# Four transformer layers on 8 cores: key-value tasks begun between the halves of the own keys, and attention 4 reordered

## The diff under test

The loads of `ct` and `kv_w` alternate by half. The first halves of tasks 0 and 1 are multiplied between the two halves of the own keys (`between`), their second halves after it. The task of batch 3, formerly `END_TASK`, is the fourth task in the sort, and the tasks' PSUM banks change (task 2 now in bank 7, task 3 in bank 4). In `retain` the second head's scaling moves from ScalarE to VectorE, the head mask product goes ahead of the second half of the `wg` product, the centred residual takes the place of filler products, and the second half of the shift product goes behind the transposes of `yn`. The column means of `w_out` move from `retain` to `attend2`.

```diff
@@ -39,9 +39,9 @@
 
 
 
-TASKS = [(0, 1, True), (1, 1, True), (2, 1, True), (4, 1, False), (3, 1, True), (5, 1, False), (6, 2, False)]
-TASK_BANKS = [0, 1, 0, 4, 1, 0, 1]
-SORT_TASKS, GAP_TASK, END_TASK = [0, 1, 2], 3, 4
+TASKS = [(0, 1, True), (1, 1, True), (2, 1, True), (3, 1, True), (4, 1, False), (5, 1, False), (6, 2, False)]
+TASK_BANKS = [0, 1, 7, 4, 0, 1, 0]
+FIRST_TASKS, SORT_TASKS, GAP_TASK = [0, 1], [0, 1, 2, 3], 4
 TASKS_AFTER = [[5], [6]]
 
 
@@ -101,7 +101,7 @@
 WARM_START = 6
 WARM_TURN = [0, 0, 2, 0, 1, 1, 0, 1]
 WARM_TURNED = [1, 0, 1, 0, 1, 0, 0, 1]
-WARM_QUERIES, WARM_WEIGHTS, WARM_GROUP_NORM = 1, 2, 2
+WARM_QUERIES, WARM_WEIGHTS = 1, 2
 
 
 
@@ -408,7 +409,6 @@
             sp.dma_start(attn0_w[:, 0, :, :].rearrange("p k d -> p (k d)"), attn0_in[:, 0:K * D]).then_inc(ld_a0, 16)
             for k in range(K):
                 sp.dma_start(ct[:, k, :], ctx_t[k * P:(k + 1) * P, :]).then_inc(ld_ct[k], 16)
-            for k in range(K):
                 sp.dma_start(kv_w[:, k, :], kv_in[:, k * 2 * D:(k + 1) * 2 * D]).then_inc(ld_kv[k], 16)
             sp.dma_start(cn[:, :, 0:D], ctx_n.rearrange("b p d -> p b d")).then_inc(ld_cn, 16)
             sp.dma_start(attn0_w[:, 1, :, :].rearrange("p k d -> p (k d)"), attn0_in[:, K * D:2 * K * D]).then_inc(ld_wo, 16)
@@ -545,11 +545,13 @@
                     last = pe.matmul(dst, source(k), w(k), start=k == 0, stop=k == K - 1)
                 return last
 
-            def own_products(dst, weights, moving, steps, ready=()):
+            def own_products(dst, weights, moving, steps, ready=(), between=()):
 
 
                 for k in range(steps):
                     if k:
+                        for j in between:
+                            keys_values(j, steps=[0])
                         for signal in ready:
                             pe.wait_ge(*signal)
                     for i in range(2):
@@ -558,10 +560,10 @@
                                              start=i == 0 and k == 0, stop=i == 1 and k == steps - 1)
                 return last
 
-            def own_keys(bank, ready=()):
+            def own_keys(bank, ready=(), between=()):
 
                 return own_products(lambda rows: ps[rows, bank, 0:P], lambda k, c: qd[:, k, c],
-                                    lambda k, b: ct[:, k, keys(b)], K, ready)
+                                    lambda k, b: ct[:, k, keys(b)], K, ready, between)
 
             def own_context(bank, width):
 
@@ -583,13 +585,12 @@
             def keys_values(j, steps=range(K)):
 
                 b, n, values = TASKS[j]
-                if j == 0:
-                    pe.wait_ge(b1_ready, 1)
-                if j == 1:
-                    pe.wait_ge(b1_ready, 3)
+                if TASK_BANKS[j] in [bank for bank, _ in B1_BANKS] and TASK_BANKS[j] not in TASK_BANKS[:j]:
+                    pe.wait_ge(b1_ready, [bank for bank, _ in B1_BANKS].index(TASK_BANKS[j]) + 1)
                 if TASK_BANKS[j] in TASK_BANKS[:j]:
-                    before = max(i for i in range(j) if TASK_BANKS[i] == TASK_BANKS[j])
-                    pe.wait_ge(vo_ready, with_values(before))
+                    last_there = max(i for i in range(j) if TASK_BANKS[i] == TASK_BANKS[j])
+                    pe.wait_ge(kf_ready, last_there + 1)
+                    pe.wait_ge(vo_ready, with_values(last_there))
                 width = 2 * D if values else D
                 for i in range(n):
                     for k in steps:
@@ -637,9 +638,9 @@
                     last.then_inc(q_ps[e], 1)
                 pe.wait_ge(ld_ct[0], 16)
                 pe.wait_ge(qd_ready[0], 1)
-                own_keys(3, ready=[(ld_ct[1], 16), (qd_ready[1], 1)]).then_inc(sc_ps, 1)
+                own_keys(3, ready=[(ld_ct[1], 16), (qd_ready[1], 1)], between=FIRST_TASKS).then_inc(sc_ps, 1)
                 for j in SORT_TASKS:
-                    keys_values(j)
+                    keys_values(j, steps=[1] if j in FIRST_TASKS else range(K))
                 pe.wait_ge(ep_ready, 1)
                 pe.transpose(ps[:, 5, 0:P], ep[:, :], ident[:, :]).then_inc(ept_ps, 1)
                 keys_values(GAP_TASK, steps=[0])
@@ -656,7 +657,7 @@
                     pe.wait_ge(av_ready[k], 1)
                     last = pe.matmul(ps[:, Y_BANK, 0:D], avt[:, k, :], attn0_w[:, 1, k, :], start=False, stop=k == K - 1)
                 last.then_inc(y_ps, 1)
-                keys_values(END_TASK)
+                pe.wait_ge(vo_ready, with_values(TASK_BANKS.index(X_BANK)))
 
             def up(g):
                 group = GROUPS[g]
@@ -861,17 +862,14 @@
                     pe.wait_ge(qd_ready[h], 3)
                     own_products(lambda rows: ps[rows, HEAD_BANKS[h], 0:P], lambda _, c: qd[:, h, c],
                                  lambda _, b: ct[:, h, keys(b)], 1).then_inc(a_ps, 1)
-                pe.matmul(ps[:, 1, 0:D], xt[:, 1, :], rest(1, 1), start=False, stop=True).then_inc(wg_ps, 1)
-
                 for h in range(2):
                     if h == 0:
                         pe.wait_ge(ld_headmask, 16)
-                    pe.wait_ge(a_ready, h + 1)
+                    pe.wait_ge(a_ready[h], 1)
                     last = pe.matmul(ps[:, 3, h * SQ:(h + 1) * SQ], a_own[:, h * P:(h + 1) * P], headmask[:, HALF:HALF + SQ],
                                      start=True, stop=True)
                 last.then_inc(at_ps, 1)
-                pe.wait_ge(offset_ready, 2)
-                centred_residual(6, D + 1)
+                pe.matmul(ps[:, 1, 0:D], xt[:, 1, :], rest(1, 1), start=False, stop=True).then_inc(wg_ps, 1)
                 pe.wait_ge(ad_ready, 1)
                 pe.wait_ge(v3_ready, 4)
                 for h in range(2):
@@ -882,15 +880,15 @@
                 for k in range(K):
                     last = pe.transpose(ps[:, 0, k * P:(k + 1) * P], wbet[:, k * P:(k + 1) * P], ident[:, :])
                 last.then_inc(wbt_ps, 1)
-                stay_busy(WARM_GROUP_NORM)
+                pe.wait_ge(offset_ready, 2)
+                centred_residual(6, D + 1)
                 pe.wait_ge(wo_ready, 1)
                 pe.wait_ge(wbt_ready, 1)
-                for k in range(K):
-                    last = pe.matmul(ps[:, Y_BANK, 0:D + 1], wbet_t[:, k, :], wo_c[:, k, :], start=False, stop=k == K - 1)
-                last.then_inc(shift_ps, 1)
+                pe.matmul(ps[:, Y_BANK, 0:D + 1], wbet_t[:, 0, :], wo_c[:, 0, :], start=False, stop=False)
                 for k in range(K):
                     pe.wait_ge(y3_ready, k + 1)
                     pe.transpose(ps[:, TURN_BANKS[k], 0:P], yn[:, k * P:(k + 1) * P], ident[:, :]).then_inc(y3t_ps, 1)
+                pe.matmul(ps[:, Y_BANK, 0:D + 1], wbet_t[:, 1, :], wo_c[:, 1, :], start=False, stop=True).then_inc(shift_ps, 1)
                 for k in range(K):
                     pe.wait_ge(y3t_ready[k], 1)
                     last = pe.matmul(ps[:, OUT_BANK, 0:D + 1], qt[:, k, :], wo_c[:, k, :], start=k == 0, stop=k == K - 1)
@@ -1103,9 +1100,8 @@
             copy(g3[:, :, :].rearrange("p h d -> p (h d)"), ps[:, 5, 0:D]).then_inc(g3_ready, 1)
             values3(3)
             act.wait_ge(rstd_ready, 7)
-            for h in range(2):
-                act.wait_ge(a_ps, h + 1)
-                act.activation(a_own[:, h * P:(h + 1) * P], ps[:, HEAD_BANKS[h], 0:P], ACT.Copy, scale=rstd[:, :]).then_inc(a_ready, 1)
+            act.wait_ge(a_ps, 1)
+            act.activation(a_own[:, 0:P], ps[:, HEAD_BANKS[0], 0:P], ACT.Copy, scale=rstd[:, :]).then_inc(a_ready[0], 1)
             act.wait_ge(wg_ps, 1)
             act.activation(wr[:, :], ps[:, 1, 0:D], ACT.Relu, scale=rstd[:, :]).then_inc(wr_ready, 1)
             act.wait_ge(wbt_ps, 1)
@@ -1454,6 +1450,8 @@
                 diagonal(TOKEN_BANKS, xt_ps, 5)
                 dve.wait_ge(rstd_ready, 5)
                 after(dve.tensor_scalar(rstd_s[:, :], rstd[:, :], D ** -0.5, None, ALU.mult))
+                after(dve.tensor_reduce(wo_means[:, :], w_out, AX.X, ALU.add))
+                step(dve.tensor_scalar(wo_c[:, :, D], wo_means[:, :], 1.0 / D, None, ALU.mult))
                 dve.wait_ge(sc_ps, 2)
                 after(dve.scalar_tensor_tensor(sc[:, :], ps[:, 4, 0:P], rstd_s[:, :], maskb[:, :], ALU.mult, ALU.add))
                 dve.tensor_reduce(negm[:, :], sc[:, :], AX.X, ALU.max, negate=True).then_inc(negm_ready, 1)
@@ -1471,9 +1469,10 @@
                 dve.tensor_tensor(offset, offset, mv[:, 0:1], ALU.add).then_inc(offset_ready, 1)
                 turned(6)
                 diagonal(Z_BANKS, z3_ps, 1)
-                after(dve.tensor_reduce(wo_means[:, :], w_out, AX.X, ALU.add))
-                after(dve.tensor_scalar(wo_c[:, :, D], wo_means[:, :], 1.0 / D, None, ALU.mult))
                 dve.tensor_tensor(wo_c[:, :, 0:D], w_out, wo_c[:, :, D].unsqueeze(2).broadcast_to([P, K, D]), ALU.subtract).then_inc(wo_ready, 1)
+                dve.wait_ge(a_ps, 2)
+                dve.wait_ge(rstd_ready, 7)
```

(6 more changed lines are left out.)

## The program it belongs to

```python
# layer 0 attention: the context is both key and value
Q = layernorm(x) @ W_q.T
scores = coef * einsum('bsd,bnd->bsn', Q, ctx)
thr = top_k(scores, 54)[0][..., -1:]                 # the sort
att = softmax(where(scores < thr, -inf, scores))
x = x + einsum('bsn,bnd->bsd', att, ctx) @ W_o.T
x = x + ffn0(layernorm(x))
# layer 1 attention uses projected keys and values of the same context
k_raw, v_raw = ctx @ Wk.T, ctx @ Wv.T                # the "tasks"
...
# layer 3 attention (retention), h = 2 heads
masked = (Q @ K.T) / sqrt(128) * decay
A = maximum(abs(masked.sum(batch)), 1.0)
O = einsum('hst,bthe->bshe', A, V)
Y = groupnorm(O) * gamma + beta
out = (relu(x @ wg) * Y) @ wo
```

## Baseline

| what | value |
|---|---|
| time, median of 3 runs | 164.28 us (164.04 to 164.84) |
| profiled execution, time | 163.9 us |
| its span, slowest core (6) | 162.1 us |
| spans of the cores | 160.1 to 162.1 us |
| TensorE busy, share of the span | 153.5 us, 95% |
| VectorE, ScalarE, GpSimd busy | 109.2, 90.3, 25.9 us |
| chain that ended last, by engine | PE 81%, DVE 6%, DMA 5%, ACT 2% |
| granted TensorE clock of core 6, 10 to 12, 12 to 14, 14 to 15, 15 to 16, 16 to 17 us | 0.50, 0.50, 0.50, 0.75, 1.00 |
| the same of core 2 | 1.00 throughout |

### Profiler output for the unedited kernel

The page is one execution under the profiler, slowest core; times in us unless marked ns, Lnnn a source line. Parts: engine busy times, 40 slices in busy tenths (PEclk is TensorE's granted clock), DMA queues, the critical chain, the costliest instruction groups (busy, mean ns, idle before and its releaser), DMA issues.

```text
span 162.1 us, 2921 instructions; the slowest of 8 cores (160.1 to 162.1 us)
## 1 busy us (share of the span) xinstructions
PE 153.5 (95%) x1052; PEld 122.2 (75%) x1052; DVE 109.2 (67%) x292; ACT 90.3 (56%) x168; POOL 25.9 (16%) x31
## 2 busy tenths in 40 slices
PE   7959999999989989999999999999999999999993
PEld 6624457678878878889966887888889976778992
DVE  4528846884779867749947699897558947465501
ACT  5505443459988866489593394765469424213420
POOL 2600314120159961000010100000000010110000
PEclk9955999999999999999999999999999999999999
DMA  5899999995992500039991049999999470000000
GB/s 68 274 322 290 245 357 293 332 347 181 287 287 103 224 4 0 4 111 328 273 294 68 0 146 277 306 290 340 334 336 357 148 234 27 4 0 0 0 0 32
DMA packets 9573, 30.48 MB, mean 188 GB/s; under 512 B 1484, under 2 KB 3543, under 8 KB 8024
## 3 DMA queue, kind: packets, MB, share of 16 engines
q1 hardware_dynamic: 9414, 30.30, 58.9%
q10 hardware_dynamic: 146, 0.01, 0.1%
HBM read 30.17 MB, written 0.13 MB: 187 GB/s over the span
## 4 chain that ended last, share of the span: by engine, by line
PE 81%; DVE 6%; DMA 5%; issue 2%; ACT 2%; SPq 1%; POOL 0%; DVEq 0%; ACTq 0%
PE ps L683 21%; PE ps L699 19%; PE ps L598 7%; PE ps L545 6%; DMA ct<-ctx_t 5%; PE ps L691 5%; PE ps L557 4%; PE ps L785 3%; PE ps L802 3%; PE ps L529 2%; PE ps L522 2%; PE ps L812 1%; PE ps L612 1%; DVE low_ring L1296 1%; PE ps L576 1%
## 5 line engine op out<-in xcount | busy, mean ns | idle before, releaser
L911 ACT ACTIVATE high_ring<-up_ring 128x1024 fp32r<-128x1024 f32 (+5 forms) x36 | 30.1, 887 | 7.8 <-DMA up_ring<-w_in 7.8
L699 PE MATMUL ps<-down_ring,ht 128*128 128x256 f32 (+1 forms) x138 | 32.9, 380 | 0.0
L1296 DVE TENSOR_TENSOR low_ring<-up_ring,high_ring 128x1024 fp32r<-128x1024 f32 (+4 forms) x30 | 28.7, 995 | 0.0
L683 PE MATMUL ps<-high_ring,xt_h 128*128 128x512 f32 (+5 forms) x72 | 27.3, 384 | 0.0
L699 PEld LDWEIGHTS ps<-down_ring,ht 128*128 128x128 f32 (+1 forms) x138 | 24.7, 190 | 3.1 <-issue 0.3
L683 PE MATMUL ps<-low_ring,xt_h 128*128 128x512 f32 (+5 forms) x72 | 25.2, 356 | 0.0
L683 PE MATMUL ps<-high_ring,xt_l 128*128 128x512 f32 (+5 forms) x72 | 19.8, 355 | 0.0
L484 POOL TENSOR_TENSOR rstd<-var_eps,mhalf 128x1 f32<-128x1 f32 x8 | 4.7, 590 | 91.6 <-DVE var_eps L1155 80.8
L997 ACT ACTIVATE s_act<-ps,rstd 128x512 f32<-128x512 f32 (+5 forms) x18 | 10.8, 601 | 12.7 <-PE ps L683 12.4
L683 PEld LDWEIGHTS ps<-high_ring,xt_h 128*128 128x128 f32 x72 | 13.6, 189 | 1.7
L683 PEld LDWEIGHTS ps<-low_ring,xt_h 128*128 128x128 f32 x72 | 13.6, 189 | 1.7
(11 more groups left out here) (219 smaller groups left out, 230.7 us busy)
## 6 DMA issues: line engine op xcount, KB each, us to landing
up_ring<-w_in SPq DMA_DIRECT2D x11, 1024.0 KB, 9.2
down_ring<-w_in SPq DMA_DIRECT2D x12, 512.0 KB, 9.1
down_ring<-w_in SPq DMA_DIRECT2D x4, 384.0 KB, 7.2
up_ring<-w_in SPq DMA_DIRECT2D x2, 768.0 KB, 13.0
ct<-ctx_t SPq DMA_DIRECT2D x2, 512.0 KB, 8.3
cn<-ctx_n SPq DMA_DIRECT2D x1, 1024.0 KB, 10.7
up_ring<-w_in SPq DMA_DIRECT2D x2, 512.0 KB, 12.6
rest_w<-rest_in SPq DMA_DIRECT2D x1, 1024.0 KB, 15.6
```

The source lines that it names most:

```text
L683: last = pe.matmul(dst, src[:, k, :], half(g, a, a + group.width), start=p == 0, stop=p == len(parts) - 1)
L699: last = pe.matmul(ps[:, Y_BANK, 0:D], ht[0:size, g % 2, a:a + P], down_ring[0:size, slot, c * D:(c + 1) * D], start=first and c == 0, sto ...
L911: return act.activation(dst, src, ACT.Copy)
L1296: last = dve.tensor_tensor(low_halves(g, a, b), weights(g, a, b), highs(g, a, b).bitcast(F32), ALU.subtract)
```

## Forecast, written ahead of the run

The prediction took TensorE to bound the kernel where the change acts. Its terms, 2.05 - 0.18 - 0.65, made +1.2 us on slow-clock cores, a little less as the slowest core varies: 165.3 us, 8 times in 10 between 164.2 and 166.3.

## Measured

Slower: a run takes 1.2% more time than it did.

The changed kernel takes 166.78 us, median of 6 executions (165.39 to 166.93); the kernel before took 164.17 us beside it (163.77 to 165.15). The ratio is 1.0123, 95% interval 1.0075 to 1.0172: slower by about 2.0 us. The forecast was 165.3 us. The six executions fall into two groups: two of 165.4 and 165.6 us, whose slowest core spans 163.3 and 163.7 us, and four of 166.8 to 166.9 us, each with at least one core of 164.7 to 165.0 us. A few executions of these kernels take over 180 us, with a lower mean granted clock on some cores; every time and ratio here leaves them out.

A forecast was written before the change was run, and what follows sets the result against it.

The forecast's parts named there:

- Attention 4: Split scalings and earlier head mask product start the decay step 0.4 us sooner; filler and half the shift product give 0.25: -0.65.
- The later sort: Attention 0: four task passes at 0.85 us before the sort move the weights' turn from 19.3 to 21.3 or 21.4: +2.05 us.
- the later of two ends: Before the weights' turn: the sort ends near 21.3 us, TensorE is free at 20.8, so the turn comes at 21.3 or 21.4.
- A core that prints the full clock: Attention 0, inserted passes: a core with a full clock pays about 1.1 us, but it isn't the slowest.
- The last task taken from the end of the attention: End of the attention: removing this 1.72 us task lets the residual start only 0.18 us sooner, awaiting ScalarE's copy of x: -0.18.
- The means of `w_out`: Moved ahead of attention 3's scores, they roughly fit in the wait there: at most +0.1 us.
- The strongest rival: Clock rises before the inserted passes, or other cores set the end; sort slips 0.3 us, attention 4's gain remains: 163.7 us; faster 0.15.

## Looking back

### Why the prediction was right in its direction and short in its size

Forecast were 165.3 us and a range up to 166.3, that is about 1.1 us over the time before. Measured were 166.78 us at the median, above that range; by the ratio of 1.0123 it is 2.0 us over the 164.17 of before.

**Main cause.** The kernel is slower because the products of the queries with the context (the own keys) end later, and the sort on VectorE, which needs them, stands behind them in full: from their end to the turn of the weights, the product that takes the sort's result, it is 5.72 us on every core. On the mean of the eight cores the own keys end at 14.07 us instead of 11.75, and the turn comes at 19.79 instead of 18.07. With loads alternated and passes inserted, and the rest as before, the kernel was 3.15 us slower (ratio 1.0192, 1.0145 to 1.0240); of that the loads alone made 1.2 us (1.0072, 1.0032 to 1.0112). Attention 4's reordering alone gave 1.2 us back (0.9928, 0.9899 to 0.9957). The sum, 1.95 us, is near the measured 2.0, though its parts are known to half a microsecond or more, and the 3.15 us hold a fall of the clock behind an idle of 2.1 us that the changed kernel doesn't have. The moved task added nothing to the turn: it was done before the sort, at 20.46 against 20.78 us on the slowest core.

**The later sort: right, and 0.35 us too large.** Forecast was that four passes at the lower clock, 0.85 us each, stand in front of the sort and move the turn on the slowest core from 19.3 to 21.3 or 21.4, +2.05. On the slowest core they took 3.42 us and the turn went from 19.13 to 20.83, +1.70: less, since this core's first own keys' products began at the same time but the clock rose at 14.1 instead of 15.5 us, and the second half took 0.62 instead of 1.08 us. The step that the later of two ends, TensorE's tasks or the sort, sets the turn held on all eight cores.

**A core that prints the full clock pays only about 1.1 us: wrong.** The forecast took a printed 1.00 at its word. Core 1 prints 1.00, and its turn went from 18.37 to 20.66 us, 2.3 later. In its chain after, the four passes take 3.12 us, 0.78 each, where the full clock has 0.43:

```profile
11.25 3.12 PE ps L599 x4
```

yet the window says

```profile
11.00:14.00 3.00, 3.00 (x12) 1.18 (x4) 0.35 (x2) 0.00 (x0) 0.00 (x0) 1.00 1.07 372
```

The trace's first record of this core's clock is at 13.63 us, and what lies before it prints as 1.00. Core 2 of the kernel before, which prints 1.00 throughout, has its first record at 13.38 us. The length of a known pass is the better gauge. With the cores put in order of their turn, every place is later, by 1.0 to 2.3 us; the fastest core went from 160.1 to 161.3 us.

**The last task taken from the end of the attention gives 0.18 us: wrong, it gives nothing, and on some cores it costs.** The stretch from the output product to the gate's product stayed 2.50 (now 2.49) us. The residual product starts 0.15 us sooner behind the output product, as forecast, and takes 0.14 us longer (0.70 for 0.56), which ate it. What the forecast left out is the clock: TensorE now idles 1.2 us there, and on core 0 of the profiled execution, its slowest, the clock then fell to half, for +1.65 us. This is the term that the forecast put at nothing. Without it 162.1 + 1.70 - 0.54 gives 163.3 us for the slowest core, which is what the two quicker executions have (163.3 and 163.7, times 165.4 and 165.6, the forecast 165.3). That the forecast meets these two is in part luck: 0.35 us too much for the sort stand against 0.29 us of gains, here and in attention 4, that didn't come. With the task moved but no passes inserted the same fall stood on six of eight cores under the old loads, and on two of eight under the alternated ones. Together, of 24 profiled cores with this idle the clock fell on nine, and on none of the 40 that have no idle there. The four slower executions of the changed kernel bear its mark: each has a core of 164.7 to 165.0 us whose mean granted clock is 0.967 to 0.990, while a clock of 0.988 or 0.989 otherwise goes with a core of 161.3 to 161.8 us. But one of them has a core of 165.0 us at a printed 1.000 too, and filling the idle with products removed the fall on all eight profiled cores and left the time where it was (ratio 1.0135, three executions from 165.4 to 167.7 us). So how much of the four slower times is this fall, and how much late starts and low clocks ahead of the sort, stays open.

**Attention 4: near in sum, wrong in its parts.** Forecast were 0.4 us from splitting the two heads' scalings over two engines, up to the decay step, and 0.25 behind it from taking filler and half of the shift product out of the path. Measured were 0.11 and 0.43, 0.54 for 0.65. The split of the scalings is worth nothing: VectorE can begin the second head's only when its product has ended, and both scalings are done 0.72 us after the first begins, where ScalarE alone took 0.74. The gain came behind the decay step, where filler and half of the shift product left the path. In time the reordering alone gave 1.2 us (0.7 to 1.7), of which the trace shows 0.6. The means of `w_out`, moved ahead of attention 3's scores, cost nothing: from the turn of attention 2's queries (L770 before, L771 after) to `g3`'s product it is 86.9 us in both.

**The strongest rival**, 163.7 us by an early rise of the clock that makes the passes cheap, happened on three cores only: on core 2 after, the rise came at 10.7 us and the four passes took 1.97 us instead of 3.42, and its turn still came 1.2 us later than before, not the 0.3 that the rival had.

### What to carry to other kernels

Before work is put in front of a long serial chain on another engine, compare two ends: when the busy engine is free for that chain's result, and when the chain ends; the later of the two sets the time, and here the sort ended between nothing and 1.6 us before TensorE was free for it, 0.6 on the mean, while the inserted work and the load ahead of it moved its start by 2.3. Work that hides in a wait is free where it is: ask what it covers, the time and the clock, before taking it away. And take the clock at the start of a kernel from the length of a known instruction.

### What the runs showed of the hardware

- An idle of 1.22 us was followed by a fall of TensorE's clock to half, at a cost of 1.65 us: on one of eight cores after the change, on six of eight with the task moved under the old loads, on two of eight with it moved under the alternated loads, on none with 1.3 us of filler in it. The same idle did nothing on the other cores. An idle of 2.1 us in front of the turn, with the passes inserted and the task left in its place, brought a fall on one core of eight.
- A load of 256 KB put ahead of the second context half in the same queue made the own keys end 0.6 us later on the mean (11.75 to 12.35), and the kernel 1.2 us slower.
- The place of the clock's first rise varied from 10.7 to 15.6 us between most cores. With the loads alternated it came at 16.6 us on one core, and with the task moved as well at 17.7 and 19.4 us on two cores where TensorE waited for the late context half.
